# First input half of a two-stream graph and LSTM kernel loaded in two pieces, statistics ahead of the preparing operations, five products on a constant tile

### Which function is being tuned?

```
h = relu(layernorm(x))
h = relu(adj @ (h @ Wg0 + bg0));  h = relu(adj @ (h @ Wg1 + bg1))      # per batch
for p in 1..4:                     # windows of p positions, no state between them
    last = LSTM_p over each window (4 gates, zero initial state)
    h[:, last position of each window] = last
x = x + h
h = relu(layernorm(x))             # layernorm: no scale, eps 1e-5
Wh = h @ W;  e = leaky(Wh@a1 + (Wh@a2).T, 0.2), masked where adj == 0
x = x + softmax(e) @ Wh
```

### What was edited?

Each stream's first half (four batches) of the first group is loaded in two pieces of two batches, each with a semaphore of its own; item n.0 waits for the first and n.1 for the second. In B's part of the START table the statistics n.0 to n.3, the moments n.4 and the items n.6, n.5 and n.7 stand ahead of the bias items; before, bias.0 stood first and bias.3, bias.4 and bias.1 stood between them. TensorE runs two products of a tile of ones with itself (512 columns, into a bank that nothing uses yet) before it waits for `early`, and three more after its two preparing products, before it walks the table.

```diff
+WARM_BEFORE, WARM_AFTER = 2, 3
@@ START["B"]
-    "B": """bias.0 n.0 n.1 n.4 bias.3 n.6 n.2 bias.4 n.3 n.5 bias.1 n.8 n.7 n.9 bias.2 U.0 U.1 H.0 split.1 M.0 H.1
+    "B": """n.0 n.1 n.4 n.6 n.2 n.3 n.5 n.7 bias.0 bias.3 n.8 bias.4 bias.1 n.9 bias.2 U.0 U.1 H.0 split.1 M.0 H.1
@@
             S.x_first_in = sem("x_first_in_" + c)
+            S.x_second_in = sem("x_second_in_" + c)
@@ dve_norm
-                    if g == 0 and piece == 0:
-                        dve.wait_ge(S.x_first_in, 16)
+                    if g == 0 and piece < 2:
+                        dve.wait_ge((S.x_first_in, S.x_second_in)[piece], 16)
@@ block.sync
             for S in (B, A):
-                load_norm(S, 0, 0, BB, S.x_first_in)
+                load_norm(S, 0, 0, 2, S.x_first_in)
+                load_norm(S, 0, 2, BB, S.x_second_in)
                 load_norm(S, 0, BB, GB)
@@ block.tensor
+            def warm_up(products):
+
+                for _ in range(products):
+                    nc.tensor.matmul(by_batch(A.ps[NBANK - 1][:, :], BB), ones[:, :],
+                                     ones[:, :].unsqueeze(1).to_broadcast([P, BB, P]), start=True, stop=True)
+
             pe.wait_ge(fills, FILLS)
+            warm_up(WARM_BEFORE)
             pe.wait_ge(early_in, 16)
             nc.tensor.matmul(A.ps[0][:, 0:P], ones[:, :], adjT_sb, start=True, stop=True).then_inc(prep_mm, 1)
             pe.wait_ge(late_in, 16)
             nc.tensor.matmul(A.ps[2][:, 0:2], WT_sb, a_sb, start=True, stop=True).then_inc(prep_mm, 1)
             pe.wait_ge(diag_ready, 1)
+            warm_up(WARM_AFTER)
             walk(pe, pe_item)
```

### What does the profiler show before the change?

How to read it: one execution, slowest core, us unless ns; L and a number is a source line. 1 busy time by engine, 2 the same in 40 slices (tenths; PEclk the granted TensorE clock), 3 DMA queues, 4 the chain that set the end, 5 groups by cost and what they waited for, 6 DMA issues and landing times.

```text
span 751.2 us, 14184 instructions
## 1 busy us (share of the span) xinstructions
PE 732.1 (97%) x4918; PEld 668.9 (89%) x4918; DVE 646.0 (86%) x1806; ACT 603.9 (80%) x1365; POOL 126.4 (17%) x266
## 2 busy tenths in 40 slices
PE   5999999999999999999999999999999999999986
PEld 4889999899989999999999999989999899989975
DVE  4988888989798888989889898898978989788985
ACT  5877886988879797797978889698796978878775
POOL 4220021122020220111201211013111122010030
PEclk9999999999999999999999999999999999999999
DMA  8100102000220003101040001300022010200011
GB/s 261 31 1 1 29 1 85 1 29 1 57 85 1 29 1 112 30 1 31 0 142 1 29 1 30 112 1 29 1 57 85 1 30 1 60 26 1 1 57 57
DMA packets 51094, 28.38 MB, mean 38 GB/s; under 512 B 976, under 2 KB 50512, under 8 KB 51024
## 3 DMA queue, kind: packets, MB, share of 16 engines
q1 hardware_dynamic: 50592, 27.00, 12.3%
q10 hardware_dynamic: 432, 0.48, 0.3%
HBM read 19.09 MB, written 8.39 MB: 37 GB/s over the span
## 4 chain that ended last, share of the span: by engine, by line
PE 91%; DVE 4%; ACT 2%; DMA 1%; issue 1%; POOL 1%; SPq 0%; POOLq 0%; DVEq 0%; ACTq 0%
PE ps_b L477 7%; PE ps_b L489 7%; PE ps_b L478 7%; PE ps_a L489 7%; PE ps_a L477 7%; PE ps_a L478 7%; PE ps_a L416 4%; PE ps_b L502 4%; PE ps_b L503 4%; PE ps_b L510 4%; PE ps_a L510 4%; PE ps_a L502 3%; PE ps_a L503 3%; PE ps_b L416 3%; PE ps_a L522 2%; PE ps_a L449 2%
## 5 line engine op out<-in xcount | busy, mean ns | idle before, releaser
L593 ACT ACTIVATE gates_a<-ps_a,bias 128x256 f32<-128x256 f32 (+2 forms) x312 | 157.3, 566 | 41.7 <-PE ps_a L510 37.3
L593 ACT ACTIVATE gates_b<-ps_b,bias 128x256 f32<-128x256 f32 (+2 forms) x312 | 161.3, 567 | 35.3 <-PE ps_b L510 28.1
L477 PE MATMUL ps_a<-h_hi_a,W_hi 128*128 128x256 f32 (+2 forms) x312 | 105.8, 352 | 0.0
L477 PE MATMUL ps_b<-h_hi_b,W_hi 128*128 128x256 f32 (+2 forms) x312 | 103.7, 345 | 0.1
L478 PE MATMUL ps_a<-h_hi_a,W_lo 128*128 128x256 f32 (+2 forms) x312 | 98.8, 329 | 0.0
L478 PE MATMUL ps_b<-h_hi_b,W_lo 128*128 128x256 f32 (+2 forms) x312 | 98.7, 329 | 0.0
L489 PE MATMUL ps_a<-h_lo_a,W_hi 128*128 128x256 f32 (+2 forms) x312 | 73.3, 331 | 0.0
L489 PE MATMUL ps_b<-h_lo_b,W_hi 128*128 128x256 f32 (+2 forms) x312 | 72.9, 330 | 0.0
L803 POOL TENSOR_SCALAR neg_mean_b<-mv_b 128x4 f32<-128x4 f32 x32 | 10.8, 336 | 356.6 <-DVE mv_b L646 356.4
L502 PE MATMUL ps_b<-t_hi_b,W_hi 128*128 128x256 f32 (+2 forms) x192 | 65.4, 347 | 0.0
L477 PEld LDWEIGHTS ps_a<-h_hi_a,W_hi 128*128 128x128 f32 x312 | 58.9, 189 | 6.4 <-ACT gates_a L593 1.4
(11 more groups left out here) (141 smaller groups left out, 1884.2 us busy)
## 6 DMA issues: line engine op xcount, KB each, us to landing
x_res_b<-in_x SPq DMA_DIRECT2D x8, 512.0 KB, 5.7
x_res_a<-in_x SPq DMA_DIRECT2D x8, 512.0 KB, 4.0
x_norm_b<-in_x SPq DMA_DIRECT2D x7, 512.0 KB, 5.0
x_norm_a<-in_x SPq DMA_DIRECT2D x7, 512.0 KB, 6.0
out_x<-xo_b SPq DMA_DIRECT2D x7, 512.0 KB, 3.6
out_x<-xo_a SPq DMA_DIRECT2D x7, 512.0 KB, 4.6
x_norm_b<-in_x SPq DMA_DIRECT2D x2, 256.0 KB, 4.1
x_norm_a<-in_x SPq DMA_DIRECT2D x2, 256.0 KB, 8.3
```

Of the source, the lines that this page charges most:

```text
L477: mm(ps, W_hi[:, p - 1, 0, c], x_hi, start=True, stop=False)
L593: nc.scalar.activation(S.gate[scratch(k)][:, gate, 0:w], S.ps[b.bank][:, 0:w], ACT.Tanh, bias=bias[:, c:c + 1], scale=1.0 if gate == G els ...
```

### How long did it take before?

| | |
|---|---|
| median of 3 runs | 751.81 us (751.58 to 752.22) |
| the profiled execution's own time | 753.02 us |
| its span in the profile | 751.2 us |
| PE (TensorE products) busy | 732.1 us, 97% |
| DVE (VectorE) busy | 646.0 us, 86% |
| ACT (ScalarE) busy | 603.9 us, 80% |
| POOL (GpSimd) busy | 126.4 us, 17% |
| share of the chain that ended last | PE 91%, DVE 4%, ACT 2%, DMA 1%, POOL 1% |

### Did it help?

The edit hardly moved the run time (+0.28%).

| | before | changed |
|---|---|---|
| median of 22 executions each | 752.04 us (751.09 to 753.29) | 753.93 us (751.28 to 756.16) |
| ratio to before | | 1.0028, 95% interval 1.0019 to 1.0037 |
| profiled execution, its span | 753.02 us, 751.2 us | 754.84 us, 753.1 us |
| TensorE busy | 732.1 us | 737.4 us |

The changed kernel is slower by 0.28%, outside the range that was given (750.6 to 752.8 us). Its executions also spread five microseconds, and the spread goes with the mean granted clock that is recorded for each: the three at 0.998 took 751.28 to 752.45 us, the two at 0.997 took 752.02 and 753.63 us, the nine at 0.995 took 753.24 to 754.76 us, the eight at 0.993 took 754.52 to 756.16 us. The kernel before spread by 2.2 us.

A forecast was written before the change was run, and what follows sets the result against it. The prediction took TensorE, gapless from 16 us, to set the end, and A's first product, released by a transfer, to set its start. Sum: 751.81 - 0.4 (A's statistics) + 0.1 (extra issues) = 751.5 us, range 750.6 to 752.8.

The forecast's parts named there:

- TensorE's unbroken work starts with stream A's first U, and a shift of that is the change in the time: Kernel start: TensorE has no gap from 16 us, so a change is worth what it moves A's first product, at 15.53 us.
- What releases that product is not the clock but a transfer: Start of stream A: its first product waits for x_norm_a's first half, landing at 9.94 us, then statistics through Relu in series.
- the two extra transfers at 0.1 us: Load queue at the start: two more issues ahead of A's first half could give back 0.1 us.
- the 0.4 us for A: A's first statistics: two run while the second piece lands, about 0.4 us less, if it lands no later.
- the constant products double the rate early, and B's gain becomes waiting: Stream B on TensorE: up to 2 us saved before 15.53 us, but this becomes waiting for A, not time.
- The price that was forecast for one of them: Constant products at TensorE's start: 0.86 us each in the fast state, 1.7 us in the slow, in idle time.
- two of 512 columns: TensorE's start: two products of 512 columns took 1.04 us, read as the rate having doubled by 14.05 us.
- The rival (753.9 us): Start: five slow products delay M_bias to near 12.1 us, A starts 2.1 us later, 753.9 us; chance of slower 0.11.

### Why was the prediction wrong?

It forecast 751.5 us, no change within 0.2%; measured were 753.93 us, slower by 0.28% (interval 0.19 to 0.37%). In what follows U, H and M are TensorE's product groups of the graph layers, each for four batches; its order is B's first and second U, B's first H, A's first U, B's M.

**Main cause.** Splitting the first half of stream B's input into two transfers pushed its second half from second to third place in the queue, where it landed at 8.26 us; before, the statistics on it began at 6.61 us without a wait. B's second U began at 13.60 us instead of 12.2 us, and TensorE, idle for 2.35 us before it, did this U, B's first H and most of the first U of stream A at half the rate, with the granted clock at 0.50 from 12 to 16 us. The work from which TensorE has no gap began 2.33 us later (18.99 against 16.66 us). The split alone, put into the kernel before, cost 0.16% (753.74 against 752.65 us, interval 0.08 to 0.25%), which is more than half of the loss. The changed kernel with the split undone was back at a median of 751.95 us, against 752.43 us before, but four of its 12 executions took about 756 us, and the interval (0.06% faster to 0.26% slower) does not show that all of the loss was gone. What the products and the new order add to the split is not resolved: without the products the changed kernel was slower by 0.21%, with the old order by 0.24%, and neither was tried alone.

**Right: TensorE's unbroken work starts with stream A's first U, and a shift of that is the change in the time.** The work behind it moved by 2.33 us, the span of the profiled execution by 1.9 us (753.1 against 751.2 us), the median by 1.9 us. The 0.4 us between the shift and the span is the tail: both profiled executions fell to half the clock there as well, which cost the kernel before 1.2 us and the changed one 0.8 us. In the profiled executions of the eight variants, which have no such fall, the time from B's M to the end was 733.2 to 733.4 us, whatever the start did.

**The step that failed: "What releases that product is not the clock but a transfer", taken to stay so.** The forecast followed only the chain that ended last before, that of A's load. A's first U stands on TensorE behind B's two U and B's H, which ended only 0.43 us before it began. This chain was the next one, and the change acted on it: in the changed kernel A's first U followed them without a gap, and what released the work was B's second half and the lower clock behind it. The forecast priced the two extra transfers at 0.1 us, for A's load alone, and did not ask what they do to B's second half: it was issued 0.53 us later and landed at least 1.65 us later.

**Wrong too: the 0.4 us for A.** The forecast let A's first statistics run while the second piece lands. With the split kept for A alone, A's second piece landed at 10.44 us, where the whole half had landed at 9.27 us without the split. The first statistics began at 9.20 us instead of 9.29 us, the third one at 10.46 us instead of 10.27 us (one execution each): no gain, since A's second piece also comes one place later.

**Half right: the constant products double the rate early, and B's gain becomes waiting.** B's first U took 1.06 us instead of about 2. But the forecast took the rate, once risen, as kept. It falls again when TensorE idles: three more products in the 2.4 us gap kept the clock at full, and the kernel took 752.7 us against 752.43 us before, slower by 0.05% instead of 0.28%, although they are added work. Of the 2.3 us, about 1.6 us is by this the clock and 0.7 us the late landing itself (A's first Relu began at 14.43 instead of 13.73 us), one execution each. Even with B's data in time, seven of 12 executions with the products took 755.8 to 756.7 us at a mean clock of 0.995; without the products, or with their idle stretches filled, none of 11 each did (on another chip). That it is the clock falling in stretches of 0.9 to 1.4 us is argued from these two runs and the recorded mean clocks, and not shown; no trace of an execution of this group was taken. Nor did the products gain anything once their gaps were filled: 752.41 us, against 751.24 us without them in the same rounds. The price that was forecast for one of them, 0.86 us fast and 1.7 us slow, was near: they took 0.94 and 1.89 us. (The "two of 512 columns" in 1.04 us, from which it is read, are two recorded instructions of one product.)

**The rival (753.9 us) had the time but not the mechanism.** It was said that the five products, if all ran slow, would hold up M_bias, a constant tile that VectorE makes from a product of TensorE ahead of A's statistics, and so these statistics. In the profiled changed kernel three of the five were fast (2.82 us), and M_bias, at 10.46 instead of 9.08 us, came late since neg_B, the tile that this product needs, stood behind B's waiting statistics (9.48 us). The rival's mechanism exists: in a variant's profiled execution these three products took 5.02 us, M_bias came at 11.52 us and A's first U at 17.29 us, and that execution took 753.43 us. How much it adds to the changed kernel's median is open.

**Not the order of items.** With the old order put back the kernel took 754.3 us against 752.43 us before, slower by 0.24%, within noise of the changed kernel's 0.28%. The new order alone, put into the kernel before, was not tried.

The page "TensorE: Matmul & The Clock Gate" of the Trainium skill, in its part on the clock gate, says that half rate is the default from which activity releases the array, and that the number of slow products differs from run to run of one kernel. The traces agree: the first two constant products took 3.78 us, 1.89 us each, and the three next 2.82 us, 0.94 us each; in a profiled execution of a variant these three took 5.02 us.

### What carries over to other kernels?

A transfer at the head of a queue that is split makes every later one stand a place further back: before splitting, list who waits for the next ones, not only for the split one. A chain that is not the critical one but ends within half a microsecond of it has to be costed as well, above all on an engine that keeps its order. Products that only raise TensorE's rate early gained nothing in any kernel here; where idle time followed them the rate was lost again (2.35 us of it in the changed kernel), at a moment when it cost about as much as a slow start did. Two single profiled executions are to be compared stage by stage: here one stretch in the tail, which the change does not touch, differed by 0.4 us of 2.

### What did the runs show of the hardware?

- The first two transfers of the queue landed early and the third late, with both sizes tried: two of 256 KB were both in use by 5.8 to 6.6 us, and the third behind them landed at 9.94 us in the kernel before, while behind two of 128 KB a third of 256 KB landed at 8.26, 8.77, 8.18, 7.71 and 8.21 us in five kernels. What holds the third back was not tried; the throughput fell for about a microsecond in the kernel before (27 to 82 GB/s from 5.3 to 6.2 us) and in the changed one (82 to 133 GB/s from 4.4 to 5.3 us).
- The granted clock of the stretches read 1.00 from 8 to 12 us in the kernel before, although sixteen small products took 4.02 us there that take half as long later. With the constant products, whose rate rose and fell again, the 0.50 is in the record. The slow rate of the start is seen only in the durations; so too in the changed kernel without its products, where groups took 1.91 to 2.05 us up to 18.67 us and every stretch read 1.00.
- A clock fall can come and go from execution to execution at one and the same place: all ten profiled executions have 1.59 us of idle time at one place of the tail, and the products behind it took 3.65 and 3.25 us in two of them and 2.23 us in eight.
- A mean clock of 0.995 instead of 0.999 is 0.4%, or 3 us of 751; in the kernel with the split undone the executions at 0.995 were longer by about 4.8 us (755.8 to 756.3 against 751.1 us for those at 0.999). What makes up the rest is open.
